# A scan over twelve head groups: groups 1 to 10 written out instead of run as an engine loop

## The chip, the cores and the metric

The kernel runs on one core of a Trainium2 chip. The metric is the device time of one execution in microseconds (us). A run's time is compared with that of the kernel before on the same chip.

## The reference, cut to what matters

Token ids pick rows of an embedding table, 64 rows of which get a learned delta. The rows pass a layer norm, a state space mixer with a residual, another layer norm and a feed forward block with ternary weights. The change lies in the mixer alone:

```python
xn = _rms(x, norm_w)
proj = xn @ in_proj_w.T                      # z, xc, B, C, dt
xc = silu(causal_conv4(xc))                  # 3072 channels = 48 heads x 64
dt = softplus(dt + dt_bias);  A = -exp(A_log)
def step(h, ins):                            # h: 48 heads x 128 states x 64
    x_t, B_t, C_t, dt_t = ins
    dA = jnp.exp(A * dt_t)[..., None, None]
    h = dA * h + B_t[..., :, None] * x_t[..., None, :]
    y_t = jnp.einsum('bhnp,bhn->bhp', h, C_t) + D_param[None, :, None] * x_t
    return (h, y_t)
y = _rms(y, inner_norm_w) * silu(z)
return x + y @ out_proj_w.T
```

There are 4 sequences of 512 tokens, 512 features, and 48 heads.

## The kernel before, in words

The program has three parts, one after the other: `front` (L79) for the embedding, the norm, and the projections that all heads share; `mixer` (L523) for the scan; `ffn` (L1175) for the feed forward block, whose own loop (L1270) the change leaves as it is.

`mixer` cuts the 48 heads into 12 groups of 4 heads (256 channels), and a group into 16 slots, one for each chunk of 128 tokens. In a slot g, s, TensorE projects 128 channels of x or z for a sequence that is four slots ahead (L772, three passes of four 128x512 matmuls, since each operand is split into a high and a low part), adds the output projection of slot s - 2 (also L772, into `p_o`), and multiplies state and decay matrix into `p_y` (L820, L822); it turns x into token order (L830), and builds the state's increment `p_s` (L836). ScalarE makes the decay matrix `m_t` (L885, L889) and the column `e_last` (L893), scales `x_dec` by it (L901), and evicts and activates (L907 to L949). VectorE does the convolution taps (L1054), the gate (L1036), the mask on `m_t` (L1071), the sum of outputs (L1003), `y` (L1089), `c_dec` (L1098) and the next state (L1105); once a group, in slot 15, it copies a scale for the next group (L985). GpSimd does squares, a low part and the decayed state (L1142 to L1163). SyncE issues every DMA: the decay rows `cum_row` and `e_row` once a slot (L681, L698), the weights of the next group (L658), pieces of the feed forward weights (L666, L671), and once a group, in slot 14, the first state `h_first` (L759).

The order of the work is written by hand: each of the five engines has its own `body(g, s)`, and runs the bodies one after the other. The engines meet only at semaphores: there is no barrier between slots or between groups. `wait` (L610) turns a count for a group and a local number into a semaphore value. `groups` (L623) is what runs the bodies. Group 0 and group 11 are written out in the program, and there g is a Python number and every waited value a constant. Groups 1 to 10 are the ten rounds of a `Fori` loop on each engine (L627) whose body is the sixteen slots of one group. In it g is in a register of the engine, and so a semaphore value, a DMA's source address or a column of `d_chan` (L1090) is worked out by register instructions ahead of the instruction that uses it. At the end of a round each engine, on its own, counts and branches back to the first slot. It does so nine times; after the tenth round it goes straight on into group 11. From group 0 into group 1 there is no branch either.

Of the kernel before, what the change touches and what calls it, by code (L numbers as in the profile page):

```python
# [46 lines left out]
GROUPS = HEADS // GH  # L47
GT = GC // P
CHUNKS = SEQ // P
SLOTS = BATCH * CHUNKS  # L50
# [472 lines left out]
def mixer(nc, d, k):  # L523
# [4 lines left out]
    with ExitStack() as ctx:  # L528
# [81 lines left out]
        def wait(eng, s, per_group, g, local, unit=1):  # L610

            v = count(per_group, g, local)
            if isinstance(v, int) and v <= 0:
                return
            eng.wait_ge(s, v * unit)
# [3 lines left out]
        def exists(g, slot):  # L619

            return not isinstance(g, int) or 0 <= g * SLOTS + slot < GROUPS * SLOTS

        def groups(eng, body):  # L623

            for s in range(-4, SLOTS):
                body(0, s)
            with eng.Fori(1, GROUPS - 1) as g:  # L627
                for s in range(SLOTS):
                    body(g, s)
            for s in range(SLOTS + 2):  # L630
                body(GROUPS - 1, s)

        def kind(s):

# [5 lines left out]
        def state_count(i, q):  # L640

            return (CHUNKS - 1) * i + min(q + 1, CHUNKS - 1)
# [4 lines left out]
        def _(sp):  # L647
# [60 lines left out]
            def body(g, s):  # L708
# [46 lines left out]
                if s == 14 and exists(g, SLOTS):  # L755

                    wait(sp, y_mm, 16, g, 13)
                    wait(sp, hdec_done, 12, g, 10)
                    sp.dma_start(h_first[:, :, :], d["h_first"][g + 1]).then_inc(h_in, 16)  # L759
            groups(sp, body)  # L760
            sp.wait_ge(piece_stored, 16 * 4 * GROUPS)

        @block.tensor
        def _(pe):
# [11 lines left out]
            def body(g, s):  # L776
# [64 lines left out]
                if isinstance(g, int) and g == 0 and s - 1 in SUM_SLOTS:  # L841
                    w = SUM_SLOTS.index(s - 1)
                    pe.wait_ge(sum_done, w + 1)
                    pe.matmul(p_mean[:, w:w + 1], k["ones"][:, :], k["sum3"][:, w:w + 1], start=True, stop=True
                              ).then_inc(mean_done, 1)
            groups(pe, body)

        @block.scalar
        def _(act):
# [25 lines left out]
            def body(g, s):  # L875
# [67 lines left out]
                if q >= 2 and exists(g, s + 4):  # L943
# [4 lines left out]
                    wait(act, xdec_done, 12, g, 3 * i)  # L948
                    act.activation(x_tok[:, (i + 1) % 2, :, j * P:(j + 1) * P], p_xt[:, :, :], ACT.Identity  # L949
                                   ).then_inc(xtok_done, 1)  # L950
            groups(act, body)

        @block.vector
        def _(dve):
# [12 lines left out]
            def parameters(g):  # L967

                wait(dve, par_in, 1, g, 1, 16)
                dve.tensor_scalar(half[:, :], params[:, 0:12], 0.5, None, ALU.mult).then_inc(par_done, 1)  # L970
                wait(dve, par_done, PAR, g, 1)
                for j in range(GT):
                    dve.tensor_scalar(head_in[:, j, :], params[:, 12 + 3 * j:15 + 3 * j], half[:, 6 * j:6 * j + 1], None,
                                      ALU.mult).then_inc(par_done, 1)
                for tap in (1, 2):
                    wait(dve, par_done, PAR, g, 1 + GT * tap)
                    for j in range(GT):
                        at = slice(0, TAPS - 1 - tap)
                        dve.scalar_tensor_tensor(out=head_in[:, j, at], in0=params[:, 12 + 3 * j + tap:15 + 3 * j],
                                                 scalar=half[:, 6 * j + tap:6 * j + tap + 1], in1=head_in[:, j, at],  # L980
                                                 op0=ALU.mult, op1=ALU.add).then_inc(par_done, 1)
# [44 lines left out]
            def body(g, s):  # L1026
# [96 lines left out]
                if s == 10 and exists(g, SLOTS):  # L1123
# [1 line left out]
                    wait(dve, tap_done, 8, g, 8)  # L1125
                    wait(dve, conv_done, 8 * TAP_OPS, g, 8 * TAP_OPS)
                    parameters(g + 1)
            groups(dve, body)

        @block.gpsimd  # L1130
        def _(pool):
            def body(g, s):
                if exists(g, s - 1) and s % 2 == 0:
                    wait(pool, sq_done, 16, g, s)
                    at = slice(((s - 2) % SLOTS) * P, ((s - 2) % SLOTS + 2) * P)
                    parts = [sq[:, j, :, :].rearrange("p n t -> p (n t)") for j in range(GT)]
                    if isinstance(g, int) and g == 0:
                        pool.tensor_tensor(k["y_acc"][:, at], parts[0], parts[1], ALU.add).then_inc(sqa_done, GT)
                    else:
                        for j in range(GT):  # L1140
                            wait(pool, sqa_done, 16, g, s - 2 + j)
                            pool.tensor_tensor(k["y_acc"][:, at], k["y_acc"][:, at], parts[j], ALU.add  # L1142
                                               ).then_inc(sqa_done, 1)
                if exists(g, s - 1):
                    wait(pool, ghi_done, 16, g, s)
                    wait(pool, o_done, 16, g, s - 3)
                    pool.tensor_tensor(g_lo[:, (s - 1) % 2, :, :], gate[:, :, :], g_hi[:, (s - 1) % 2, :, :],  # L1147
                                       ALU.subtract).then_inc(glo_done, 1)
                if s >= -1 and exists(g, s + 1):
                    i, q = (s + 1) // CHUNKS, (s + 1) % CHUNKS  # L1150
                    at = slice(((s + 1) % SLOTS) * P, ((s + 1) % SLOTS + 1) * P)
                    wait(pool, e_in, 16, g, s + 2, 16)
                    if q < CHUNKS - 1:
                        if q == 0:
                            state = h_first
                            if i % BATCH == 0:
                                wait(pool, h_in, 1, g, i // BATCH + 1, 16)
                        else:
                            state = h_next
                        wait(pool, h_done, 12, g, state_count(i, q) - 1)  # L1160
                        if q == 0:
                            wait(pool, cdec_done, 16, g, s + 2)
                        pool.tensor_tensor(h_dec[:, :, :], state[:, :, :],  # L1163
                                           e_row[:, :, P - 1:P].to_broadcast([P, GH, HEAD]), ALU.mult
                                           ).then_inc(hdec_done, 1)
                if isinstance(g, int) and g == 0 and s == 12:
                    pool.wait_ge(sized, 11)
                    pool.memset(k["y_acc"][:, (SLOTS - 2) * P:], 0.0).then_inc(cleared, 1)
                    pool.memset(k["acc"][:, SLOTS - 2:, :], 0.0).then_inc(cleared, 1)
                    pool.wait_ge(cleared, 2)  # L1170

            groups(pool, body)


def ffn(nc, d, k):  # L1175
# [560 lines left out]
```

## Time and profile before

| what | us |
|---|---|
| three runs, median | 1639.69 (1638.73 to 1643.43) |
| the profiled execution | 1645.04 |
| its span, first to last instruction | 1643.1 |
| TensorE busy in the span | 1467.5 |
| VectorE busy | 1301.1 |
| ScalarE busy | 1185.2 |
| GpSimd busy | 550.7 |

The mixer's scan takes the stretch from about 158 us to 1377 us of the span; the slots of groups 1 to 10 lie between about 270 and 1289 us. Times in the rows are from the span's start. "Busy" counts an engine's arithmetic, not its register, branch, semaphore and DMA issuing instructions. TensorE's matmuls are pipelined and their ends modelled. TensorE's clock has two levels, 1.2 and 2.4 GHz; the profile gives the granted one as a share of 2.4.

### The profile page before, as it was taken

Reading aid. Unit: us, or ns where it says so; the run is one execution under the profiler, and the core shown is the slowest. Engines: PE = TensorE matmul, PEld = TensorE weight load, DVE = VectorE, ACT = ScalarE, POOL = GpSimd, SP = SyncE. Lnnn points to the kernel's source line nnn. Section 1 sums busy time; section 2 is a strip of 40 time slices with the busy share of each in tenths; the row PEclk is TensorE's granted clock in tenths of the full one; section 3 lists DMA queues with packets and bytes.
Section 4 is the critical chain, followed back from the end, with each engine's and each line's share of the span. In section 5 each row is a group of like instructions: output and inputs, shape, how many; then the busy total and the mean of one; then the engine's idle time right before and its main releaser. Section 6 shows DMA issues by size and latency. Waiting matters only on the chain. (4 is left out here: it accounts for less than half of the span.)

```text
span 1643.1 us, 33174 instructions
## 1 busy us (share of the span) xinstructions
PE 1467.5 (89%) x8726; PEld 1064.4 (65%) x8726; DVE 1301.1 (79%) x2776; ACT 1185.2 (72%) x2900; POOL 550.7 (34%) x641
## 2 busy tenths in 40 slices
PE   6765899999999999899999989999999995389998
PEld 2554677777777777676776767777677773144443
DVE  7323789888878888788887888888888896788885
ACT  2444997867878678686886868868778773278886
POOL 6320223323333233332333323333233332145442
PEclk6787999999999999999999999999999998699999
DMA  5137653434334343333333334434333434500000
GB/s 135 39 96 227 198 175 112 125 112 116 124 101 123 112 116 124 100 123 111 116 125 103 121 113 113 125 105 122 115 108 128 123 97 149 196 7 20 26 19 33
DMA packets 101561, 182.11 MB, mean 111 GB/s; under 512 B 16304, under 2 KB 25776, under 8 KB 99696
## 3 DMA queue, kind: packets, MB, share of 16 engines
q1 hardware_dynamic: 100128, 176.47, 35.2%
q0 software_dynamic: 1280, 4.20, 1.2%
q14 instruction: 129, 1.06, 0.2%
q8 instruction: 24, 0.39, 0.1%
HBM read 164.76 MB, written 15.86 MB: 110 GB/s over the span
## 5 line engine op out<-in xcount | busy, mean ns | idle before, releaser
L885 ACT ACTIVATE m_t<-cum_row,cum_col 128x128 f32<-128x128 f32 x768 | 244.3, 391 | 60.6 <-PE p_y L822 44.0
L772 PE MATMUL p_proj<-x_hi,wi_hi 128*128 128x512 f32 x768 | 247.3, 445 | 27.3 <-DVE conv L1058 13.5
L1147 POOL TENSOR_TENSOR g_lo<-gate,g_hi 128x256 fp32r<-128x256 f32 x192 | 152.5, 794 | 226.2 <-issue 143.5
L1054 DVE SCALAR_TENSOR_TENSOR conv<-p_proj,half,conv 128x511 f32<-128x511 f32 (+2 forms) x288 | 214.7, 745 | 6.8
L772 PE MATMUL p_proj<-x_lo,wi_hi 128*128 128x512 f32 x768 | 218.8, 408 | 0.0
L772 PE MATMUL p_proj<-x_hi,wi_lo 128*128 128x512 f32 x768 | 214.7, 402 | 0.0
L772 PEld LDWEIGHTS p_proj<-x_hi,wi_hi 128*128 128x128 f32 x768 | 144.8, 196 | 64.9 <-DVE conv L1058 17.3
L1142 POOL TENSOR_TENSOR y_acc<-y_acc,sq 128x256 f32<-128x256 f32 x178 | 132.1, 742 | 162.3 <-ACT sq L910 155.4
L1098 DVE TENSOR_TENSOR c_dec<-e_row,c_t 128x512 f32<-128x512 f32 x192 | 131.9, 687 | 67.6 <-DMA e_row<-ecum_scratch 67.2
L1163 POOL TENSOR_TENSOR h_dec<-h_next,e_row 128x256 f32<-128x256 f32 x96 | 84.6, 882 | 268.1 <-DVE h_next L1105 268.1
L1071 DVE TENSOR_TENSOR m_t<-m_t,cb 128x512 f32<-128x512 f32 x192 | 141.9, 739 | 40.9 <-ACT e_last L893 40.0
L772 PEld LDWEIGHTS p_proj<-x_lo,wi_hi 128*128 128x128 f32 x768 | 150.3, 196 | 36.9
L772 PEld LDWEIGHTS p_proj<-x_hi,wi_lo 128*128 128x128 f32 x768 | 148.7, 194 | 36.7
L901 ACT ACTIVATE x_dec<-x_tok,e_last 128x64 f32<-128x64 f32 x576 | 152.3, 335 | 0.2
L822 PE MATMUL p_y<-m_t,x_tok 128*64 128x128 f32 x1536 | 149.4, 273 | 0.0
L1444 POOL TENSOR_TENSOR u<-ff_h,g 128x512 f32<-128x512 f32 x64 | 95.7, 1504 | 149.0 <-DVE ff_h L1573 148.6
L1337 PE MATMUL p_w<-tern,q_t 128*128 128x512 bf16 x512 | 121.2, 386 | 15.4 <-DVE ff_h L1573 11.7
L836 PE MATMUL p_s<-x_dec,b_tok 128*128 128x256 f32 x288 | 100.2, 431 | 36.5 <-ACT x_dec L901 36.4
L941 ACT ACTIVATE th_x<-conv 128x512 f32<-128x512 f32 x96 | 60.4, 629 | 93.5 <-DVE conv L1058 93.0
L1003 DVE TENSOR_TENSOR acc<-acc,p_o 128x512 f32<-128x512 f32 x178 | 120.8, 679 | 6.3 <-PE p_o L772 5.4
L889 ACT ACTIVATE m_t<-m_t 128x512 f32<-128x512 f32 x192 | 121.4, 632 | 6.1
L772 PE MATMUL p_o<-wo_hi,g_hi 128*128 128x512 f32 x384 | 122.1, 399 | 4.0 <-DVE acc L1003 3.8
(194 smaller groups left out, 2923.8 us busy)
## 6 DMA issues: line engine op xcount, KB each, us to landing
cum_row<-cum_scratch SPq DMA_DIRECT2D x192, 256.0 KB, 3.2
e_row<-ecum_scratch SPq DMA_DIRECT2D x192, 256.0 KB, 3.5
stage<-in_w_in SPq DMA_DIRECT2D x48, 256.0 KB, 3.4
acc<-in_w_ffn SPq DMA_DIRECT2D x12, 1024.0 KB, 7.5
stage<-in_w_ffn SPq DMA_DIRECT2D x48, 256.0 KB, 4.0
stage<-in_w_out SPq DMA_DIRECT2D x24, 256.0 KB, 3.1
tern_scratch<-piece SPq DMA_DIRECT2D x48, 128.0 KB, 2.2
tern<-tern_scratch SPq DMA_DIRECT2D x12, 512.0 KB, 5.8
```

Source lines behind the costliest of these rows:

```text
L772: last = pe.matmul(out, w[c], x[c], start=(p == 0 and c == 0 and not begun), stop=(p == len(passes) - 1 and c == len(w) - 1 and not more))
L822: last = pe.matmul(to, x_tok[:, i % 2, q, h * HEAD:(h + 1) * HEAD], m_t[:, s % 2, h, :], start=False, stop=True)
L885: ins = act.activation(m_t[:, (s + 1) % 2, h, :], cum_row[:, h, :], ACT.Relu, scale=-1.0, bias=cum_col[:, at, h:h + 1])
L889: act.activation(m_t[:, (s + 1) % 2, :, :], m_t[:, (s + 1) % 2, :, :], ACT.Exp, scale=-1.0).then_inc(e_done, 1)
L901: ins = act.activation(x_dec[:, h, :], x_tok[:, i % 2, q, h * HEAD:(h + 1) * HEAD], ACT.Identity, scale=e_last[:, s % 2, h:h + 1])
L1003: dve.tensor_tensor(k["acc"][:, t, :], k["acc"][:, t, :], p_o[:, :], ALU.add).then_inc(acc_done, 1)
L1054: dve.scalar_tensor_tensor(out=cv[:, back:], in0=p_proj[j % 2][:, 0:SEQ - back], scalar=half[:, 6 * j + tap:6 * j + tap + 1], in1=cv[:, ba ...
L1071: dve.tensor_tensor(m_now, m_now, k["cb"][:, (s + 1) % SLOTS, :].unsqueeze(1).to_broadcast([P, GH, P]), ALU.mult).then_inc(m_done, 1)
L1098: dve.tensor_tensor(c_dec[:, :, :], e_row[:, :, :], k["c_t"][:, at].unsqueeze(1).to_broadcast([P, GH, P]), ALU.mult).then_inc(cdec_done, 1)
L1142: pool.tensor_tensor(k["y_acc"][:, at], k["y_acc"][:, at], parts[j], ALU.add).then_inc(sqa_done, 1)
L1147: pool.tensor_tensor(g_lo[:, (s - 1) % 2, :, :], gate[:, :, :], g_hi[:, (s - 1) % 2, :, :], ALU.subtract).then_inc(glo_done, 1)
L1337: last = pe.matmul(p[n % 2][:, :], q_t[:, t[1] % 2, w * KT + c, :], tern[:, w, at:at + DIM], start=(c == 0), stop=(c == KT - 1))
```

## The change

`groups` takes no engine and opens no loop. It calls `body` for every group with g as a Python number, the slots in the same order as before (from slot -4 in group 0, and up to slot 17 in group 11). The five calls lose the engine's argument. The bodies aren't touched: with a number for g, `wait` gives constants, and the addresses are constants.

```diff
-        def groups(eng, body):
-
-            for s in range(-4, SLOTS):
-                body(0, s)
-            with eng.Fori(1, GROUPS - 1) as g:
-                for s in range(SLOTS):
+        def groups(body):
+
+            for g in range(GROUPS):
+                for s in range(0 if g else -4, SLOTS if g < GROUPS - 1 else SLOTS + 2):
                     body(g, s)
-            for s in range(SLOTS + 2):
-                body(GROUPS - 1, s)
...
-            groups(sp, body)
+            groups(body)
...
-            groups(pe, body)
+            groups(body)
...
-            groups(act, body)
+            groups(body)
...
-            groups(dve, body)
+            groups(body)
...
-            groups(pool, body)
+            groups(body)
```

## Rows read from the trace of the kernel before

**Rows 1.** The page's parts 1 and 2: busy time, and granted clock in 40 slices
```profile
PE 1467.5 (89%) x8726; PEld 1064.4 (65%) x8726; DVE 1301.1 (79%) x2776; ACT 1185.2 (72%) x2900; POOL 550.7 (34%) x641
...
PEclk6787999999999999999999999999999998699999
```

**Rows 2.** Busy by stretch: us; PE, PEld, DVE, ACT, POOL busy (records); PEclk, DMA share, GB/s
```profile
380.00:460.00 80.00, 79.38 (x496) 61.30 (x496) 71.33 (x146) 64.38 (x181) 29.15 (x37) 1.00 0.41 119
363.00:369.80 6.80, 4.08 (x30) 2.98 (x28) 1.73 (x5) 2.31 (x7) 0.62 (x1) 1.00 0.20 76
369.80:376.70 6.90, 5.98 (x14) 4.79 (x15) 4.77 (x10) 5.84 (x19) 3.61 (x5) 0.51 0.44 139
```

**Rows 3.** Waits within 377 to 1283 us: who waited; us in total, times, longest
```profile
PE p_s L836 <- ACT x_dec L901: 30.0, 8, 4.2
```

**Rows 4.** ScalarE in order of time, end of group 1 and start of group 2
```profile
361.91 0.60 ACT L949 ACTIVATE x_tok<-p_xt 128x512 f32<-128x512 f32 x1 [1.01 <-PE p_xt L830]
367.32 1.28 ACT L885 ACTIVATE m_t<-cum_row,cum_col 128x128 f32<-128x128 f32 x4 [4.81 <-PE p_y L822]
```

**Rows 5.** VectorE in order of time, the same place
```profile
363.44 0.15 DVE L985 COPY inv_now<-inv_all 128x1 f32 x1
366.53 0.42 DVE L1036 TENSOR_TENSOR gate<-y,z 128x256 f32<-128x256 f32 x1 [2.94 <-issue]
...
369.68 0.69 DVE L1071 TENSOR_TENSOR m_t<-m_t,cb 128x512 f32<-128x512 f32 x1 [2.13 <-ACT e_last L893]
```

**Rows 6.** ScalarE in order of time, end of group 10 and start of group 11
```profile
1283.88 0.60 ACT L949 ACTIVATE x_tok<-p_xt 128x512 f32<-128x512 f32 x1 [0.90 <-PE p_xt L830]
1284.38 1.27 ACT L885 ACTIVATE m_t<-cum_row,cum_col 128x128 f32<-128x128 f32 x4
```

**Rows 7.** Instructions of line 627: duration ns min/median/max, first and last start
```profile
L627 ACTq COMPARE_BRANCH  x10: 40/45/45, 362.0 to 1284.0; - x10
L627 PEldq COMPARE_BRANCH  x10: 76/208/234, 360.6 to 1282.5; - x10
```

**Rows 8.** VectorE in order of time: `y` of slots 15 and 1 at three group borders
```profile
264.76 0.59 DVE L1089 SCALAR_TENSOR_TENSOR y<-conv,d_chan,p_y 128x128 f32<-128x128 f32 x2
...
1181.59 0.59 DVE L1089 SCALAR_TENSOR_TENSOR y<-conv,d_chan,p_y 128x128 f32<-128x128 f32 x2
...
1199.22 0.60 DVE L1089 SCALAR_TENSOR_TENSOR y<-conv,d_chan,p_y 128x128 f32<-128x128 f32 x2
...
1283.85 0.59 DVE L1089 SCALAR_TENSOR_TENSOR y<-conv,d_chan,p_y 128x128 f32<-128x128 f32 x2
...
1295.91 0.60 DVE L1089 SCALAR_TENSOR_TENSOR y<-conv,d_chan,p_y 128x128 f32<-128x128 f32 x2
```

**Rows 9.** Busy by stretch, cut at those starts (columns as in rows 2)
```profile
264.76:277.40 12.64, 12.64 (x79) 9.84 (x78) 9.81 (x21) 11.46 (x32) 4.34 (x6) 1.00 0.47 142
1181.59:1199.22 17.63, 14.27 (x74) 10.92 (x73) 9.98 (x21) 10.95 (x30) 4.25 (x6) 0.81 0.37 105
1283.85:1295.91 12.06, 12.06 (x75) 9.35 (x75) 9.64 (x21) 11.15 (x31) 4.29 (x6) 1.00 0.50 152
```

**Rows 10.** Line 759, the DMA of slot 14: duration ns, first and last start
```profile
L759 SPq DMA_DIRECT2D h_first<-in_h_first x11: 332/333/361, 256.2 to 1275.2; - x11
L759 SPq FUSED_REGOPS  x10: 37/37/37, 352.9 to 1275.1; - x10
```

**Rows 11.** Instructions of line 615, semaphore waits and their register work (ns min/median/max)
```profile
L615 DVEq ALU_OP  x1010: 40/40/52, 266.0 to 1283.3; - x169
L615 ACTq ALU_OP  x640: 35/35/38, 267.5 to 1281.5; - x160
L615 PEldq ALU_OP  x480: 32/32/39, 264.9 to 1282.2; - x160
```

**Rows 12.** Busy by stretch, slots 1 to 6: of group 10 (loop), of group 11 (written out)
```profile
1199.22:1234.82 35.60, 35.60 (x227) 27.66 (x226) 32.06 (x64) 28.23 (x79) 13.50 (x16) 1.00 0.41 115
1295.91:1331.42 35.51, 35.35 (x224) 27.02 (x223) 32.00 (x65) 27.79 (x78) 12.66 (x16) 1.00 0.38 108
```

**Rows 13.** DMA queues of instruction code, 165 to 355 us: packets, MB, share
```profile
q8 instruction: 9, 0.15, 0.3%
q14 instruction: 13, 0.11, 0.2%
```

**Rows 14.** The same, 390 to 1260 us: q8 has no row there
```profile
q14 instruction: 92, 0.75, 0.3%
```

**Rows 15.** The same, 1289 to 1376 us
```profile
q8 instruction: 4, 0.07, 0.3%
q14 instruction: 6, 0.05, 0.2%
```

## The prediction

> **What bounds the kernel now.** The page comes first [rows 1]: TensorE is busy 89% of the span, more than any other engine, and its clock dips in slices at the start and near 1400 us, while a slice of the scan shows 9 throughout. That average hides two different states, so the next view is busy time by stretch [rows 2]. Inside a group TensorE is the bound: in 80.00 us of group 2 it is busy 79.38, and VectorE 71.33. At the end of a round of the loop it is not: of the 6.80 us from 363.00 it is busy 4.08, and in the next 6.90 us it is busy 5.98, but with a granted clock of 0.51, the lower level of 1.2 GHz, to which it fell after that idle time. The list of waits says who keeps TensorE idle: over eight rounds it waits 30.0 us for `x_dec` of ScalarE, in eight waits, 3.75 us each [rows 3], and nothing else there costs TensorE more than a few us in all. So the time to be had inside the scan lies at the nine places where a round ends.
>
> ScalarE in order of time shows why `x_dec` is late [rows 4]. Its last operation of group 1 ends at 362.51, and the first of group 2 starts at 367.32, 4.81 us later. The profile puts this wait down to TensorE's `p_y`, but the branch record lies in between, and the same pair at the end of group 10, where the branch falls through, is back to back: 1283.88 plus 0.60 gives 1284.48, and the next starts at 1284.38 [rows 6]. VectorE has the same hole of 2.94 us, named issue, and then waits 2.13 us for `e_last`, which comes late by ScalarE's hole [rows 5]. The branch instruction itself lasts 45 ns on ScalarE and 208 ns on TensorE [rows 7]; what is long is the time to the first instruction behind it. TensorE's own branch costs it nothing that is seen. It goes idle since the others are late.
>
> **The change, part by part.** Four things change: nine jumps back go, the clock dips behind them go, register instructions go, and more distinct code is brought to the engines.
>
> Jumps and clock dips have one price together, since both lie between two fixed points: the `y` of slot 15 and the `y` of slot 1 of the next group [rows 8]. That stretch holds slots 15 and 0, the same work at every border [rows 9]: with a jump (groups 9 to 10) 17.63 us, without (10 to 11) 12.06, without (0 to 1) 12.64. In both without, TensorE is busy all the time, at clock 1.00: the hole is not replaced by another wait, and the records of each engine (74, 79 and 75 matmuls, 30 to 32 of ScalarE) say that the work is the same but for records that are missing. After the change every border is like the last one, where slot 0 has constants too. That is 17.63 - 12.06 = 5.57 us a jump, 50.1 us for nine. The lower bound takes the other border: 17.63 - 12.64 = 4.99, or 44.9 us. A second reading checks this over whole groups [rows 10]: the DMA of slot 14 goes out at 256.2 in group 0, 352.9 in group 1 and 1275.1 in group 10. Group 0 to group 1, with no jump, is 96.7 us; the nine periods behind it, with one jump each, are (1275.1 - 352.9) / 9 = 102.47. The difference is 5.77, or 51.9 us for nine, in which two slots with constants are included.
>
> The rule that speaks against so large a gain is in the Trainium skill, Advanced Engine Details and Errata, section Control Flow Timing, which gives about 108 ns for a compare and branch. By it nine jumps would be an estimated 1 us, and the sum about nothing. The trace agrees with it for the record of the branch alone, 45 to 208 ns [rows 7], and not for the time to the next instruction [rows 4, 5]. Another page, Runtime: NRT & Kernel Launch, section Instruction fetch mechanics, says that a taken branch whose target is outside a small window stalls for a fetch of its page; that fits the holes.
>
> Register instructions: the waits of one line carry 1010 on VectorE of 40 ns, 640 on ScalarE of 35 ns and 480 on TensorE of 32 ns, 40.4, 22.4 and 15.4 us [rows 11]. Sequencers work ahead of their engines, and inside a group TensorE is the bound, so nearly all of this is covered: by TensorE's matmuls. The nearest test is slots 1 to 6 of the last group of the loop against the same slots of the written out one: 35.60 against 35.51 us [rows 12], 0.09 us. For slots 1 to 14 of ten groups that is 0.09 / 6 x 14 x 10 = 2.1 us; slot 0 and 15 are in the price of the border. Group 1's slot 0 gains 12.64 - 12.06 = 0.6 us. If this cover were gone, the most it could cost or give back is what TensorE is idle inside a group: 0.62 in 80 us [rows 2], 7.5 us over 964 us. So this term is 2.7, between 0 and 7.5. Also SyncE drops a register load and a move ahead of DMAs; it is behind no hole in the written out groups, and counts as nothing.
>
> Code: the queue q8 brings nothing from 390 to 1260 us [rows 14], but 9 packets of 16 KB in 190 us of groups 0 and 1 [rows 13] and 4 in 87 us of group 11 [rows 15]. I read it as TensorE's, whose loop stays in its memory after the first round. Written out, groups 2 to 10 ask for about one packet in 21 us, some 45 more. The other engines' q14 brings 92 packets in 870 us with jumps, 10.6 in 100 us, and 6.8 in 100 us without, so it falls. The stretch of group 11, with both queues at work, is no slower than the loop [rows 12], and the borders without a jump have TensorE busy throughout [rows 9]: price nothing, with a bound of 0.09 us a packet (the size of the difference that rows 12 could hide), or 4 us.
>
> Sum: 50.1 + 2.1 + 0.6 = 52.8, say 53 us. Against the profiled execution's 1645.04 us that makes 1592.0; that execution lies 5.35 us above the median of the runs, 1639.69, and against the median the forecast is 1586.7 us. Nothing ahead of the scan or behind it is touched. What is late next at a border is `p_y` for `y`, that is, TensorE itself.
>
> **The rivals.**
>
> The hole closes only by half. ScalarE's is the longest, but SyncE, VectorE and GpSimd have their own, and in a steady run of groups something that these jumps hid, as the landing of `e_row`, could show. For it: such waits stand at every border. Against it: both borders without a jump. Half of 53 is 26.5, which gives 1613. Chance 0.06.
>
> The register work was on the path. If VectorE's 40.4 us came off on top, the time would be 1546. Against it: rows 12, and TensorE's idle share. Chance 0.05.
>
> Slower: TensorE's code arrives late. Each of the 45 packets would stop it, for as long as VectorE stops behind its jump, 2.94 us [rows 5]: 45 x 2.94 = 132 us, and 1587 + 132 = 1719 us. It decides the sign from 53 / 45 = 1.2 us a packet. For it: in the loop TensorE needs no code at all, and after the change it needs the most. Against it: 4 packets in group 11, and TensorE busy 35.35 of 35.51 us there. Chance 0.04.
>
> No change: the border itself costs the 5 us, and not the jump, or the compiled program is the same; then 1639.7 less the 2.7 of the registers, 1637. Against it: the two borders without a jump do the same work. Chance 0.03. It is also what the 108 ns of the page would make.
>
> **How the numbers follow.** The forecast has 0.82. Its own range runs from the lower price of the border (44.9), no register term and 4 us for code, a gain of 41, that is 1598, to 51.9 + 7.5 with some rounding for a jump dearer than the one measured, a gain of 62, that is 1577. The rivals outside it hold 0.18, so the range asked for is the same: 1577 to 1598. A measurement of this kernel can tell 0.3%, 4.9 us, from no change. Faster by more: 0.82 + 0.06 + 0.05 = 0.93. Within: 0.03. Slower: 0.04.
>
> **What the profile of the changed kernel would show.** ScalarE's `m_t` behind `x_tok` at each border within 0.5 us; no wait of TensorE for `x_dec` of 3 to 4 us; a granted clock of 1.00 from 158 us to the end of the scan; two slots at any border in 12.1 us, and 96.5 us from one `h_first` DMA to the next; no branch of line 627; q8 with some 65 packets in place of 24; busy times as before. It would be wrong if slots 1 to 14 grew, above all with TensorE idle for issue near q8's packets, or if the DMA periods stayed above 100 us.

## The result and the profile after

The changed kernel takes 1590.69 us (median of four runs, 1590.08 to 1591.1) against 1641.34 for the kernel before in the same comparison (four runs; the three of the table and one more). The ratio is 0.9692, interval 0.9674 to 0.9709: 50.65 us, or 3.1%, faster. The profiled execution takes 1590.37 us, 54.67 less than the one before.

The page, where rows 1 stood for before, with its first row (span and number of records):

```profile
span 1588.6 us, 29547 instructions
...
PE 1446.8 (91%) x8726; PEld 1047.2 (66%) x8726; DVE 1292.9 (81%) x2776; ACT 1183.9 (75%) x2900; POOL 543.6 (34%) x641
...
PEclk6887999999999999999999999999999997799999
...
q8 instruction: 68, 1.11, 0.3%
q14 instruction: 81, 0.66, 0.1%
```

The count of arithmetic on each engine is that of [rows 1], there are 3,627 records fewer (33174 before), register and branch instructions on balance, and q8 brings 68 packets of code in place of 24.

ScalarE in order of time at the border of groups 1 and 2, which answers to [rows 4]:

```profile
359.15 0.60 ACT L945 ACTIVATE x_tok<-p_xt 128x512 f32<-128x512 f32 x1 [1.30 <-PE p_xt L826]
359.64 1.27 ACT L881 ACTIVATE m_t<-cum_row,cum_col 128x128 f32<-128x128 f32 x4
```

VectorE there, which answers to [rows 5]:

```profile
360.69 0.15 DVE L981 COPY inv_now<-inv_all 128x1 f32<-128x1 f32 x1
360.76 0.42 DVE L1032 TENSOR_TENSOR gate<-y,z 128x256 f32<-128x256 f32 x1
361.09 0.68 DVE L1059 SCALAR_TENSOR_TENSOR z<-z,p_proj 128x512 f32<-128x512 f32 x1
361.92 0.69 DVE L1067 TENSOR_TENSOR m_t<-m_t,cb 128x512 f32<-128x512 f32 x1
```

Both holes are gone, and so is VectorE's wait for `e_last`. Busy time by stretch (us; PE, PEld, DVE, ACT, POOL busy with records; granted clock, DMA share, GB/s): slots 15 and 0 of groups 9 and 10, which answers to [rows 9], and the inside of group 2, which answers to [rows 2]:

```profile
1132.27:1144.94 12.67, 12.67 (x80) 9.92 (x79) 9.73 (x22) 11.39 (x32) 4.27 (x6) 1.00 0.53 146
380.00:460.00 80.00, 79.60 (x499) 61.31 (x500) 70.03 (x146) 64.88 (x183) 25.86 (x36) 1.00 0.42 126
```

17.63 us have become 12.67 at the same border, with TensorE busy all the time at a granted clock of 1.00. What TensorE waits for from 300 to 1283 us (who, us in total, times, longest); the 30.0 us of [rows 3] aren't there any more:

```profile
PE p_proj L768 <- DVE conv L1054: 5.0, 15, 0.8
PE p_o L768 <- DVE acc L999: 0.2, 1, 0.2
```

**Where the time went.** The slots can be cut at the starts of `y` (L1085, before L1089), of which each of the 192 slots has two; the second is taken. Means over groups 1 to 10, in us:

| stretch | before | after | gain |
|---|---|---|---|
| slots 15 and 0, the nine borders with a jump | 17.74 | 12.56 | 5.18 x 9 = 46.6 |
| slots 1 to 14, ten groups | 84.68 | 84.07 | 0.61 x 10 = 6.1 |
| group 1's slot 0 and group 10's slot 15 together | 12.39 | 12.50 | -0.1 |
| groups 1 to 10 in all | 1018.8 | 966.3 | 52.5 |

A second profile of the changed kernel (taken for the third comparison, below) has 12.75 for the borders and 83.97 for slots 1 to 14: borders that differ by less than some 0.2 us can't be told apart.

Outside it the spans of the two profiled executions differ by 2.0 us in all (`front` 4.7 shorter, group 0 2.5 longer, group 11 1.1 longer, `ffn` and the end 0.9 shorter), in parts that the change leaves alone.

### The profile page after: what moved, and what is told of

The parts are those of the page before. It is cut to its first block and busy times, and to the rows that moved or that the text cites. A ratio compares the mean times of both kernels' runs of the same rounds, so it can differ in the third digit from the quotient of the medians.

```text
span 1588.6 us, 29547 instructions
## 1 busy us (share of the span) xinstructions
PE 1446.8 (91%) x8726; PEld 1047.2 (66%) x8726; DVE 1292.9 (81%) x2776; ACT 1183.9 (75%) x2900; POOL 543.6 (34%) x641
## 5 line engine op out<-in xcount | busy, mean ns | idle before, releaser
L768 PE MATMUL p_proj<-x_hi,wi_hi 128*128 128x512 f32 x768 | 239.8, 434 | 25.8 <-DVE wi_lo L959 13.1
L1143 POOL TENSOR_TENSOR g_lo<-gate,g_hi 128x256 fp32r<-128x256 f32 x192 | 147.6, 769 | 223.7 <-issue 109.7
L768 PE MATMUL p_proj<-x_lo,wi_hi 128*128 128x512 f32 x768 | 211.5, 397 | 0.0
L768 PE MATMUL p_proj<-x_hi,wi_lo 128*128 128x512 f32 x768 | 211.0, 396 | 0.0
L768 PEld LDWEIGHTS p_proj<-x_hi,wi_hi 128*128 128x128 f32 x768 | 139.5, 191 | 66.0 <-DVE conv L1054 19.2
L768 PEld LDWEIGHTS p_proj<-x_lo,wi_hi 128*128 128x128 f32 x768 | 145.3, 189 | 35.2
L768 PEld LDWEIGHTS p_proj<-x_hi,wi_lo 128*128 128x128 f32 x768 | 144.7, 188 | 35.2
L1067 DVE TENSOR_TENSOR m_t<-m_t,cb 128x512 f32<-128x512 f32 x192 | 137.9, 718 | 26.4 <-ACT e_last L889 25.6
L816 PE MATMUL p_y<-c_dec,h_next 128*64 128x128 f32 x1152 | 119.8, 286 | 5.7 <-DVE h_next L1101 5.7
```

Source lines behind the costliest of these rows:

```text
L768: last = pe.matmul(out, w[c], x[c], start=(p == 0 and c == 0 and not begun), stop=(p == len(passes) - 1 and c == len(w) - 1 and not more))
L1067: dve.tensor_tensor(m_now, m_now, k["cb"][:, (s + 1) % SLOTS, :].unsqueeze(1).to_broadcast([P, GH, P]), ALU.mult).then_inc(m_done, 1)
```

## The experiments

The theory (J in the expectations): what costs is a jump to code that is no longer in the engine's memory; ScalarE's hole sets the border, VectorE's is smaller, and the other three have none. The rivals: every engine's hole adds its share (H), the register instructions cost (R), or any taken jump costs (A). The runs made three comparisons: the first four kernels on one chip, the next three on another, and the last four on that second chip again. Each ratio is to the kernel before in the same comparison, whose medians were 1643.58, 1644.62 and 1643.39 us. For the slots the means are taken as in the table above; "above" means against the changed kernel's 1590.69.

### One engine's loop at a time

`groups` gets an argument that keeps the loop of the kernel before on the engines named:

```diff
-        def groups(body):
+        def groups(eng, body, looped=False):
+            if looped:
+                for s in range(-4, SLOTS):
+                    body(0, s)
+                with eng.Fori(1, GROUPS - 1) as g:
+                    for s in range(SLOTS):
+                        body(g, s)
+                for s in range(SLOTS + 2):
+                    body(GROUPS - 1, s)
+                return
...
-            groups(body)
+            groups(act, body, looped=True)
```

ScalarE alone:

> Only ScalarE keeps the loop over groups 1 to 10 (nine jumps, register code); the other four engines are written out. Theory J (the jump's hole on ScalarE, 4.8 us before m_t, sets the border): nearly all of the gain is lost, nine borders of some 17 us again in place of 12.5, 1590.7 + 9 x 4.6 = about 1632 us, and the clock dips come back. Rival H (the holes of the engines add up, each with its share): about half, 1615. Rival R (the register instructions are what costs, spread over the engines): ScalarE has 760 of some 2900, at most 1604.

Measured: 1643.43 us, ratio 0.9993 (0.9976 to 1.001). All of the gain is gone, more than the 1632 expected: a border costs 5.2 us and not 4.6, and slots 1 to 14 are as long as before, too. Borders take 17.77 us (17.74 before), and slots 1 to 14 take 84.73 (84.68 before). ScalarE in order of time at the border of groups 9 and 10, the busy row of that border, and what TensorE waits for most from 300 to 1283 us (total, times, longest):

```profile
1180.81 0.60 ACT L954 ACTIVATE x_tok<-p_xt 128x512 f32<-128x512 f32 x1 [0.85 <-PE p_xt L835]
1186.63 1.28 ACT L890 ACTIVATE m_t<-cum_row,cum_col 128x128 f32<-128x128 f32 x4 [5.22 <-PE p_y L827]
```

```profile
1180.77:1198.36 17.59, 13.55 (x75) 10.44 (x75) 9.64 (x22) 11.19 (x31) 4.27 (x6) 0.90 0.41 107
```

```profile
PE p_s L841 <- ACT x_dec L906: 36.5, 9, 4.4
```

One engine's jumps make the whole loss. The profile names `p_y` as what `m_t` waited for, though TensorE's last `p_y` had ended at 1180.2, over 6 us earlier: of a hole in front of an instruction it shows only the last wait, not the missing code. The code shows in the queues of the page, here of the kernels with ScalarE's and with VectorE's loop, against 81 packets in the changed kernel:

```profile
q14 instruction: 111, 0.91, 0.2%
```

```profile
q14 instruction: 108, 0.88, 0.2%
```

A loop holds less distinct code than ten written out groups, and yet either of them makes its engine fetch more, some 3 packets a jump. In the kernel before, each of ScalarE's nine holes (362.0 to 367.3 us is the first) has 4 or 5 packets of q14 in it, and the first 6 us of the changed kernel's border from 359 us have none. The hole has two parts: 3.4 us from the branch to the first register instruction, at 1184.35, and 2.1 us from the second register instruction to the record behind it. No run shows what the second part is.

VectorE alone:

> Only VectorE keeps the loop. Theory J: its hole is 2.9 us a jump, and at the border it has little slack, so 1 to 3 us a jump, 1600 to 1618 us, say 1608; less than ScalarE's alone. Rival H: 2.9 x 9 = 26 us, 1617. Rival R (register instructions): VectorE has the most of them, 1080, so this kernel would be the slowest of the three that loop on some engines, over 1610, with slots 1 to 14 longer and not the border.

Measured: 1611.79 us, ratio 0.9807 (0.9773 to 0.9842), 21 above and within the range expected. Borders take 14.64 us, 2.08 more than in the changed kernel, which is 18.7 of the 21. VectorE at the border of groups 9 and 10, the busy row, and what TensorE waits for most:

```profile
1154.49 0.14 DVE L990 COPY inv_now<-inv_all 128x1 f32 x1
1157.44 0.42 DVE L1041 TENSOR_TENSOR gate<-y,z 128x256 f32<-128x256 f32 x1 [2.81 <-issue]
```

```profile
1152.30:1166.78 14.48, 14.15 (x84) 10.53 (x83) 10.22 (x21) 12.18 (x34) 4.78 (x6) 1.00 0.49 129
```

```profile
PE p_proj L777 <- DVE conv L1063: 18.6, 31, 1.1
PE p_proj L777 <- DVE z L1068: 2.2, 3, 1.3
```

The hole of 2.8 us reaches TensorE as short waits for `conv` and `z`, none over 1.3 us, and the granted clock stays at 1.00 from 171 us to the end of the scan. The time is over the 1610 that R named, but the loss lies at the borders, where R had none, and VectorE, with the most register instructions, is not the slowest of the three: both speak against R.

TensorE, SyncE and GpSimd:

> TensorE, SyncE and GpSimd keep the loop, ScalarE and VectorE are written out. Theory J: these three show no fetch behind their jump (first instruction 0.2 to 0.3 us after it), so no hole: within 4 us of the changed kernel, 1591 to 1595, all of it register instructions. Rival H: each jump costs, 1600 or more. Theory C (TensorE's code streaming costs a little in the changed kernel): this one would be faster than the changed one, by up to 4 us, 1587.

Measured: 1594.59 us, ratio 0.9697 (0.9663 to 0.973), within the 1591 to 1595 expected. Borders 12.80 us, 0.24 more, which the second profile of the changed kernel has as well (12.75). Its q8 brings 24 packets, as before:

```profile
q14 instruction: 72, 0.59, 0.1%
q8 instruction: 24, 0.39, 0.1%
```

So q8 is TensorE's queue: with GpSimd's loop alone (below) it brings 68 packets, and the 44 more, 0.72 MB, are too much for SyncE, which has 53 records in a group where TensorE has 1,272. A kernel in which TensorE needs none of the 44 is no faster than the changed one. That bounds what streaming TensorE's code costs, but does not show it to be nothing, since this kernel carries the register instructions of three engines, which may hide as much as they cost. The holes do not add up: 17.74 less 12.56 is 5.2, and ScalarE's alone gives 5.2, VectorE's alone 2.1. VectorE's lies in the shadow of ScalarE's.

### Register instructions without a jump

```diff
-            with eng.Fori(1, GROUPS - 1) as g:
-                for s in range(SLOTS):
-                    body(g, s)
+            for n in range(1, GROUPS - 1):
+                with eng.Fori(n, n + 1) as g:
+                    for s in range(SLOTS):
+                        body(g, s)
```

> Groups 1 to 10 written out ten times as loops of one round each: g is in a register with all its register instructions, and no jump is taken. Theory J: all but the register term, 3 to 6 us slower than the changed kernel, 1593 to 1597. Rival R: close to the kernel before, 1641.

Measured: 1594.33 us (1589.93 to 1598.44), ratio 0.9706 (0.9668 to 0.9743). Its first row shows that it tests something else:

```profile
span 1588.1 us, 29674 instructions
```

29674 records are 127 more than the changed kernel's, not some 3,600, and ScalarE has 82 of the register operations `ALU_OP` where the changed kernel has 72 and the kernel before 722: in the program that ran, the counter of a loop of one round had become a constant. So the time lies in the range expected without testing what it was to test. The run only shows that ten branches an engine that aren't taken cost nothing that can be told. The register term has to come from the next two runs.

### Fewer jumps

```diff
-            with eng.Fori(1, GROUPS - 1) as g:
-                for s in range(SLOTS):
-                    body(g, s)
+            with eng.Fori(0, (GROUPS - 2) // 2) as r:
+                for n in (1, 2):
+                    for s in range(SLOTS):
+                        body(2 * r + n, s)
```

> The loop on all engines, but two groups a round: five rounds, four jumps in place of nine, all register instructions kept. Theory J: 1641.3 - 5 x 5.2 = 1615 us, holes and clock dips at four borders only. Rival S (a longer body makes each jump dearer, since more engines leave their code memory, TensorE with twice its code above all): four jumps with a hole of TensorE too, 1620 or more. Rival R: no change to the kernel before, 1641.

Measured: 1618.14 us, ratio 0.9841 (0.9825 to 0.9858), 26.5 less than the kernel before, for five jumps fewer. The borders inside a round take 12.3 to 13.0 us, with registers but without a jump; the four with a jump take 17.7 to 18.4, mean 18.05, some 0.3 dearer than before. The branch rows (ns min/median/max) show what else has changed:

```profile
L627 SPq COMPARE_BRANCH  x5: 40/45/55, 456.2 to 1256.0; - x5
L627 PEldq COMPARE_BRANCH  x5: 83/4757/4850, 457.3 to 1257.1; - x5
L627 ACTq COMPARE_BRANCH  x5: 40/45/45, 458.8 to 1258.5; - x5
```

TensorE's branch took 208 ns in [rows 7] and takes 4757 now: a round of one group stayed in its code memory, a round of two does not. SyncE has a hole of 4.0 to 4.5 us too. What TensorE waits for from 300 to 1283 us has changed with it:

```profile
PE p_proj L773 <- issue: 14.4, 4, 3.7
PE p_proj L773 <- DVE conv L1059: 9.1, 20, 0.8
```

The waits for `x_dec` are gone. At each of the four jumps TensorE now stands still for some 3.6 us by its own hole, at a `p_proj` ahead of the `p_s` that used to wait for ScalarE, and the two holes overlap. So the number of jumps decides, as J says, and TensorE has the hole that S asks for; but a jump has become dearer by 0.3 us only, and the time lies between J's 1615 and S's 1620.

Five groups a round (`Fori(0, (GROUPS - 2) // 5)`, with n from 1 to 5) leave one jump:

> The loop on all engines with five groups a round: two rounds, one jump, all register instructions kept. Between nine jumps and four the time fell by 5.1 us a jump. Theory J: one jump, 5.5 to 7 us (with two groups a round TensorE and SyncE had holes of their own), and the register instructions 3 to 6 us, so 8.5 to 13 us above the changed kernel. Rival: with more code than any engine's memory holds, a single jump is much dearer than the 5 us, 20 us above or more. If the register instructions cost nothing, 5.5 to 7 us above.

Measured: 1605.26 us, ratio 0.976 (0.9744 to 0.9777), against 1591.15 for the changed kernel in the same comparison: 14.1 above, a little over the 8.5 to 13 expected and under the rival's 20. The jump's border takes 19.4 us, 6.8 more than the changed kernel's 12.56, with all five engines out of their code. With two rounds, a branch's first start and the last start of the register instruction behind a jump belong to the same jump:

```profile
L627 SPq FUSED_REGOPS  x2: 59/66/74, 261.0 to 752.2; - x2
L627 ACTq FUSED_REGOPS  x2: 78/80/83, 264.0 to 754.6; - x2
L627 DVEq FUSED_REGOPS  x2: 81/84/88, 264.7 to 756.5; - x2
L627 POOLq FUSED_REGOPS  x2: 64/68/73, 265.6 to 756.5; - x2
...
L627 SPq COMPARE_BRANCH  x2: 45/50/54, 747.8 to 1241.3; - x2
L627 PEldq COMPARE_BRANCH  x2: 82/3107/6132, 749.2 to 1242.8; - x2
L627 ACTq COMPARE_BRANCH  x2: 40/42/45, 750.6 to 1244.1; - x2
L627 DVEq COMPARE_BRANCH  x2: 55/59/63, 752.6 to 1245.8; - x2
L627 POOLq COMPARE_BRANCH  x2: 40/46/53, 753.3 to 1246.5; - x2
```

SyncE waits 752.2 - 747.8 = 4.4 us for its code, ScalarE 4.0, VectorE 3.9, GpSimd 3.2, and TensorE's branch lasts 6.1. The single longest wait of TensorE is again its own:

```profile
PE p_proj L773 <- issue: 5.1, 1, 5.1
```

The rest of the 14.1, 7.3 us, is put down to the register instructions of ten groups: the slots give 84.62 - 84.07 = 0.55 a group in slots 1 to 14, and the borders without a jump take some 12.7 us against 12.56. That makes 6 to 7 us in ten groups; the second profile of the changed kernel, with 83.97 and 12.75, makes 6.

### A jump to near code

```diff
+                if 1 <= g < GROUPS - 2:
+                    with eng.Fori(0, 2):
+                        eng.wait_ge(raw_in[0], 16)
```

> The changed kernel with a loop of two rounds around one satisfied wait put behind each of groups 1 to 9, on every engine: nine taken jumps again, but to a target a few instructions back. Theory J (what costs is that the target's code is gone, not the jump): some 0.3 us a jump or hidden, 1591 to 1594. Rival A (any taken jump costs its engine some 3 to 5 us): 1635 or more.

(The diff is against the changed kernel.) Measured: 1595.01 us (1591.92 to 1597.87), ratio 0.9696 (0.968 to 0.9713), 1 us over the range expected by the time, and by the ratio not to be told from the changed kernel's 0.9692. Nine jumps an engine are there again, with 0.11 to 0.16 us from the branch to the next record on SyncE, ScalarE, VectorE and GpSimd; the page has 82 packets on q14 (81 in the changed kernel), and the borders take 12.89 us, 0.3 more than in the first profile of the changed kernel and 0.1 more than in the second. A falls: a taken jump is cheap as long as its target is near.

The feed forward part's loop shows the same by itself. It was written out as well:

```diff
-            with eng.Fori(3, TILES // 2 - 1) as g:
-                for t in range(2):
-                    body((g, t))
...
+            for t in range(TILES + 3):
+                body((0, t))
```

> The changed kernel with the feed forward part's loop (five rounds... as many as its 16 tiles leave after the six written ahead) written out too. Its jumps show 0.2 to 0.4 us to the next instruction, no fetch behind them. Theory J: at most 1 us for jumps and 1 to 3 us for register instructions: 1587 to 1590.7. Rival A: 3 us a jump, 1581 or less.

Measured: 1589.87 us, ratio 0.9675 (0.9659 to 0.9691), which can't be told from the changed kernel's 0.9692 or, in the third comparison, 0.9685. That loop has four rounds and so three jumps (not the five rounds of the expectation); its rounds are short, and its jumps cost nothing that matters. Writing it out isn't a gain that could be shown.

### Is it the length of the round?

> The changed kernel once more, on the chip of the next three: what they are compared with. Ratio to the kernel before 0.969, as measured.

Measured: 1591.15 us, ratio 0.9685 (0.9668 to 0.9701).

GpSimd has no hole in the kernel before. In these two kernels its round is made longer by waits that are always satisfied, once as a loop, once written out:

```diff
+                if not (isinstance(g, int) and g in (0, GROUPS - 1)):
+                    for n in range(40):
+                        pool.wait_ge(raw_in[n % 2], 16)
```

> Only GpSimd keeps the loop, and 40 satisfied waits stand behind its work in each slot of groups 1 to 10, so that its round is more than 400 instructions long in place of some 110. Theory J (the length of the round decides, not the engine): the first instruction behind its jump comes 3 to 4 us late in place of 0.3, and q14 brings more packets. The time: GpSimd idles 1.6 to 2.3 us at the border anyway, so 0 to 2 us a jump, up to 18 us above the kernel padded without a loop. Rival (GpSimd keeps its code, or the hole belongs to ScalarE and VectorE as engines): 0.3 us again.

> The changed kernel with the same 40 waits a slot on GpSimd and no loop: the control of the run before. At some 20 ns each they keep GpSimd's sequencer 0.8 us a slot; its engine is idle two thirds of the time, so 0 to 8 us above the changed kernel.

Measured: 1626.89 us with the loop, ratio 0.9892 (0.9876 to 0.9909), 1603.98 without, ratio 0.9765 (0.9739 to 0.979). Both are above what was expected. The waits themselves cost 12.8 us and not up to 8: the 40 leave 19 or 20 records a slot, but these follow each other at 87 ns and not at 20. The jumps cost 22.9 on top of them and not up to 18. Borders take 15.42 against 12.73 us, 2.7 each; the hole reaches TensorE through VectorE, whose `conv` it waits for 31.3 us in 39 waits, against 11.7 in 24 without the loop (from 300 to 1330 us). The page has 123 packets on q14 with the loop and 106 without. GpSimd in order of time at one border, with the loop and without:

```profile
1171.58 0.73 POOL L1168 TENSOR_TENSOR h_dec<-h_first,e_row 128x256 f32<-128x256 f32 x1 [4.73 <-DVE c_dec L1103]
1176.41 1.55 POOL L1147 TENSOR_TENSOR y_acc<-y_acc,sq 128x256 f32<-128x256 f32 x2 [4.09 <-issue]
```

```profile
1147.44 0.71 POOL L1168 TENSOR_TENSOR h_dec<-h_first,e_row 128x256 f32<-128x256 f32 x1 [3.57 <-DVE c_dec L1103]
1150.08 1.55 POOL L1147 TENSOR_TENSOR y_acc<-y_acc,sq 128x256 f32<-128x256 f32 x2 [1.93 <-ACT sq L915]
```

The first record behind GpSimd's nine jumps comes 2.8 to 4.3 us after the branch, in place of 0.2 to 0.3. A hole has come to an engine that had none, by length alone. Put together, counted in trace records of one round on the engine's own queue: no hole at 64 (ScalarE, the feed forward part's loop), 106 (GpSimd), 136 (VectorE, the feed forward part's loop), 180 (SyncE) and 210 (GpSimd, two groups); a hole of 2.7 to 4.5 us at 356 (SyncE, two groups), 380 (VectorE), 401 (ScalarE), 426 (GpSimd padded) and 519 (GpSimd, five groups). TensorE has none at 724 records besides 600 matmuls, and one at twice that. The Trainium skill, Runtime: NRT & Kernel Launch, section Instruction fetch mechanics, says that most engines hold two blocks of 256 instructions and TensorE four times as much, and that a branch out of them waits for a fetch. These runs show the order: TensorE keeps by far the longest round. They do not show that a loop of up to 512 instructions stays: rounds of 356 to 426 records already miss.

## Why the prediction was right, point by point

**The mechanism.** It said that the time lies at the nine ends of a round, that the target's code is missing there, and that ScalarE's hole decides. The loop on ScalarE alone brought the whole loss back, near jumps cost next to nothing, length made a hole on GpSimd, and every kernel with a long round brings more packets of code. All of this is shown.

**The price of a border** is 5.18 us in the table, 46.6 in all, against 5.57 and 50.1 predicted. The step that looks off is "after the change every border is like the last one" [rows 9]: the changed kernel's borders take 12.56 us and not 12.06. One border was a thin base; those without a jump take 12.1 to 13.5 us over all the traces, and the one taken is the shortest of them. But most of the difference is made by the cut at slot 15. With constants on ScalarE slot 14 is 0.35 us shorter (5.04 before, 4.70 after), and slot 15 is longer by about as much (5.26 in group 10 before, 5.67 on average after). That it is ScalarE's can be read from the kernels with one loop: slot 14 takes 5.06 us where ScalarE has registers, and 4.64 to 4.70 where it hasn't. Nothing is gained or lost by it: slots 14 and 15 of group 10, where no jump lies, take together 10.29 us before, 10.44 after, and 10.26 to 10.46 in all the traces. Cut one slot earlier, at the `y` of slot 14, the stretch to slot 1 takes 22.79 us before and 17.26 after. That is 5.53 a jump, 49.8 for nine, the predicted price. The second profile of the changed kernel has 17.45, which makes 5.34 a jump, 48.1.

**The register term** was predicted as 2.7 us, and slots 1 to 14 give 6.1. Of these, some 3.5 are slot 14, the same shift once more. Slots 1 to 13 take 79.63 us before and 79.37 after (79.27 in the second profile), which is 2.6 to 3.6 in ten groups. So these are not two errors that cancel, but one cut seen from both sides: 50.1 + 2.7 = 52.8 was forecast for groups 1 to 10, and 52.5 was measured. How well the small term is known is another matter. The traces without register code in the loop's place and without padding have 79.27 to 79.56 in slots 1 to 13, a spread of 3 us in ten groups, and the kernel with five groups a round puts the term at 6 to 7. It lies between some 1 and 7 us, within the bound of 7.5 from TensorE's idle share; that 2.7 lies so near the first figure is in part luck, since it was drawn from a single difference of 0.09 us [rows 12].

**The clock dips.** They were priced together with the holes, which was right: there is one at each jump in the kernels where ScalarE loops, and none from group 1 to group 10 where VectorE's or GpSimd's loop alone has a hole. In the border of groups 9 and 10, 17.63 us long [rows 9], TensorE is idle for 17.63 - 14.27 = 3.36, and the same work takes 14.27 us busy in place of 12.67, 1.60 at the lower clock: 3.36 + 1.60 = 4.96, all of the difference.

**The signs in the profile** came as forecast, with two exceptions. `m_t` starts 0.49 us behind `x_tok`, no wait for `x_dec` is left, line 627 has no branch, q8 has 68 packets for the 65 forecast, and the DMA of slot 14 goes out every (1220.3 - 254.1) / 10 = 96.6 us for 96.5:

```profile
L755 SPq DMA_DIRECT2D h_first<-in_h_first x11: 362/377/379, 254.1 to 1220.3; - x11
```

The exceptions are the border's 12.56 for 12.1, and the clock, which was to be 1.00 from 158 us on and falls once more in group 0, which the change leaves alone:

```profile
165.20:168.60 3.40, 3.05 (x20) 2.54 (x20) 3.29 (x8) 3.07 (x8) 1.46 (x2) 0.50 0.45 136
```

**Against the median** the gain is 50.65 us, not 53, and the time 1590.69 us, not 1586.7. Of these 4 us, 1.65 are the kernel before, whose median was 1639.69 with three runs and is 1641.34 with four. The profiled execution of before lay 5.35 us over the median of three, that of the changed kernel 0.32 under its own. In the third comparison the medians differ by 52.2. Nothing in the profile tells which is nearer.

**The rivals.** That the hole closes only by half, no change, and slower all fall: q8 brings 45 packets from 390 to 1260 us, as many as forecast, and TensorE is busy 79.60 of 80 us. Of the register work on the path (R) 1 to 7 us hold, and not the 40.4.

## What to carry to other kernels

A loop round on an engine is next to free as long as all its instructions stay in that engine's code memory. Once they don't, the engine stands still for some 3 to 6 us at each jump, and the kernel here lost 2.1 us (VectorE alone) to 6.8 us (all five) by it. So count the records of a round for each engine, and look at the time from the branch to the next instruction, not at the branch; on TensorE the branch itself gets long. The holes of the engines overlap, and the one that hurts most sets the price. Writing out ScalarE and VectorE alone brought the whole gain here within 4 us (1594.59 against 1590.69), and writing out all but ScalarE brought nothing. Where a loop can't be written out whole, more work in a round buys fewer jumps, each a little dearer.

## What the runs showed of the hardware that was not expected

Between 210 records a round (GpSimd) and 356 (SyncE) the code of a round stops staying, if these engines have equal memories, which no run shows: the bounds are 180 and 356 for SyncE, 210 and 426 for GpSimd, 136 and 380 for VectorE, and 64 and 401 for ScalarE. For TensorE they are 1,324 and twice that, records and matmuls together. VectorE's jumps left TensorE no wait over 1.3 us and the granted clock at 1.00 through groups 1 to 10; ScalarE's left it idle for 4.4 us at the longest, and the clock fell to 1.2 GHz at each border. And forty waits a slot that never wait, on an engine that is busy a third of the time, cost 12.8 us over ten groups, 12.8 / 160 = 0.08 us a slot: in the trace they are 19 or 20 records, 87 ns from one to the next.
